# Attention scores from bf16 stacks of six terms in place of fp32 products, with a new order of steps

**Trace summary.** The page is one execution under the profiler, slowest core; times in us unless marked ns, Lnnn a source line. Parts: engine busy times, 40 slices in busy tenths (PEclk is TensorE's granted clock), DMA queues, the critical chain, the costliest instruction groups (busy, mean ns, idle before and its releaser), DMA issues.

```text
span 3978.9 us, 67585 instructions
## 1 busy us (share of the span) xinstructions
PE 3670.1 (92%) x27488; PEld 2588.5 (65%) x27488; DVE 1520.4 (38%) x4708; ACT 1307.0 (33%) x2337; POOL 783.6 (20%) x1099
## 2 busy tenths in 40 slices
PE   7999999999999999999999998898988889888898
PEld 4566666666666666666666666666666666666666
DVE  2233333333333333333333444444444444444442
ACT  2233333333332333333333333333333333333332
POOL 1111111211111111111211222222222222222210
PEclk7677868888786887878787899999999999999988
DMA  2000000000000000000000000000000000000000
GB/s 64 14 10 11 16 9 13 13 12 15 11 16 9 11 16 11 16 9 15 12 11 13 12 9 12 12 12 12 11 12 11 11 12 12 12 12 12 9 9 5
DMA packets 68435, 52.47 MB, mean 13 GB/s; under 512 B 7680, under 2 KB 67360, under 8 KB 67872
## 3 DMA queue, kind: packets, MB, share of 16 engines
q1 hardware_dynamic: 68128, 48.14, 5.1%
HBM read 12.98 MB, written 8.39 MB: 5 GB/s over the span
## 4 chain that ended last, share of the span: by engine, by line
PE 83%; ACT 4%; DVE 3%; SPq 3%; issue 3%; DMA 2%; POOL 2%; ACTq 0%; DVEq 0%; POOLq 0%
PE side L730 43%; PE pair L730 36%; PE side L741 4%; ACT probs_c L507 3%; SPq L287 2%; DMA c_queries<-max_t 2%; POOL probs_c L414 2%; DVE acc L707 1%; ACT hidden L527 1%; DVE y_b L695 1%; DVE lat_n L555 1%; DVE xm L675 1%; SPq L293 0%; DMA f_queries<-shift_f 0%; DVE maxima L658 0%
## 5 line engine op out<-in xcount | busy, mean ns | idle before, releaser
L658 DVE TENSOR_REDUCE maxima<-pair 128x4 f32<-128x1024 f32 (+1 forms) x384 | 470.0, 1224 | 714.9 <-PE pair L730 713.8
L730 PE MATMUL side<-xm_t,w 128*128 128x256 f32 x2048 | 635.5, 443 | 0.0
L527 ACT ACTIVATE hidden<-side,b 128x256 f32<-128x256 f32 x1024 | 424.1, 471 | 634.8 <-PE side L730 634.2
L730 PEld LDWEIGHTS side<-w,hidden 128*128 128x128 f32 x4096 | 549.9, 212 | 59.3 <-ACT hidden L527 42.0
L730 PE MATMUL side<-w,hidden 128*128 128x128 f32 x4096 | 571.9, 299 | 15.5 <-ACT hidden L527 15.0
L730 PE MATMUL pair<-c_keys,c_queries 8*128 8x256 f32 (+1 forms) x4096 | 546.8, 402 | 0.0
L507 ACT ACTIVATE probs_c<-pair 128x1024 f32<-128x1024 f32 x384 | 379.4, 1022 | 493.4 <-PE pair L730 493.4
L414 POOL TENSOR_SCALAR_AFFINE_SELECT probs_c<-probs_c 128x512 f32<-128x512 f32 (+1 forms) x384 | 302.5, 788 | 1211.4 <-ACT probs_c L507 1211.4
L695 DVE TENSOR_TENSOR y_b<-side,b 128x256 f32<-128x256 f32 x256 | 108.7, 425 | 987.8 <-PE side L730 987.8
L730 PEld LDWEIGHTS side<-xm_t,w 128*128 128x128 f32 x2048 | 411.2, 221 | 103.4 <-issue 55.5
L730 PEld LDWEIGHTS pair<-c_keys,c_queries 8*128 8x128 f32 x4096 | 356.8, 216 | 163.4 <-issue 136.5
(11 more groups left out here) (124 smaller groups left out, 3201.1 us busy)
## 6 DMA issues: line engine op xcount, KB each, us to landing
c_queries<-qk SPq DMA_DIRECT2D x128, 64.0 KB
c_keys<-qk SPq DMA_DIRECT2D x128, 64.0 KB
x_in<-in_x SPq DMA_DIRECT2D x32, 128.0 KB, 2.2
f_keys<-x_ct SPq DMA_DIRECT2D x64, 64.0 KB
f_queries<-x_ct SPq DMA_DIRECT2D x64, 64.0 KB
layer_out<-acc_out SPq DMA_DIRECT2D x32, 128.0 KB, 1.8
x_in<-layer_out SPq DMA_DIRECT2D x32, 128.0 KB, 3.2
out_x<-acc_out SPq DMA_DIRECT2D x32, 128.0 KB, 3.4
```

The lines of the kernel that those rows point to most:

```text
L527: last = nc.scalar.activation(hidden[:, e % 2, j, :], side(name, n)[:, i * T:(i + 1) * T], ACT.Relu, bias=b_1[:, e * J + j:e * J + j + 1])
L658: nc.vector.reduce_max(maxima[:, c, :].rearrange("p (i j) -> p i j", i=2)[:, :, j:j + nj], ps[:].rearrange("p i (j k) -> p i j k", j=nj), ...
L730: return nc.tensor.matmul(o, lhs_t, rhs, start=start, stop=stop, skip_group_check=over)
```

**Timings so far.**

| quantity | before |
|---|---|
| median of 3 runs | 3971.42 us (3945.45 to 3999.21) |
| profiled execution, its own time | 3980.6 us |
| its span, first to last instruction | 3978.9 us |
| PE busy | 3670.1 us (92%) |
| PE weight loads busy | 2588.5 us (65%) |
| DVE busy | 1520.4 us (38%) |
| ACT busy | 1307.0 us (33%) |
| POOL busy | 783.6 us (20%) |
| share of PE in the chain that ended last | 83% |
| mean granted TensorE clock | 0.839 of full speed |
| DMA packets | 68435, 52.47 MB |

**Task.**

```python
x = x + attn_a(layernorm(x))
x = x + ffn(layernorm(x), ...)
x = x + attn_b(layernorm(x), W)
x = x + ffn(layernorm(x), ...)
# attn_a: 16 heads of 8
x_centered = xh - jnp.mean(xh, axis=1, keepdims=True)
corr = jnp.einsum('bthd,bThd->bhtT', x_centered, x_centered)
out = jnp.einsum('bhtT,bThd->bthd', jax.nn.softmax(corr, axis=-1), xh)
# attn_b: one head of 128, band of 64
scores = jnp.einsum('bqd,de,bke->bqk', repr, W, repr)
probs = softmax(where(abs(q - k) > 64, -1e9, scores))
return repr + relu(probs @ repr)
# ffn: x = x + mla_attention(rmsnorm(x)); x = x + moe(rmsnorm(x))
# mla_attention: 16 heads of 8, q and k with rope, k and v from a 64-wide latent
scores = jnp.einsum('bhqd,bhkd->bhqk', q, k) / np.sqrt(HEAD_DIM)
attn = softmax(where(causal, scores, -inf))
# moe: argmax over 4 experts of width 512; all four are computed, one is kept
```

**Patch.** Queries and keys are each split into three bf16 parts: high, the rest's high (mid), and what is left (low). ACT makes the high and mid parts by copies, DVE makes the rests by subtraction (f_h, f_r, f_m, f_l for layer 1; qk_h, qk_r, qk_m, qk_l for the causal scores). The parts are written to DRAM in six slots, and read back as stacks of 48 rows for each head (49 with the shift row), so that one bf16 product sums six products of parts. The shift row and its partner are bf16 as well; the partner holds -1. There are three buffers of causal stacks in place of two, the causal stages run a round later, and the steps of every engine have a new order.

```diff
-KEYED = HD + 1
+Q_SLOTS = {"h": (0, 3, 1), "m": (3, 2, 1), "l": (5, 1, 1)}
+K_SLOTS = {"h": (1, 3, 2), "m": (0, 2, 4), "l": (2, 1, 1)}
+TERMS = 6
+DEEP = TERMS * HD
+KEYED = DEEP + 1
+RING = 3
...
-LAG = {"load": -1, "pre": 0, "first": 1, "pro": 2, "core": 3, "post": 4, "experts": 5}
+LAG = {"load": -1, "pre": 0, "first": 1, "pro": 2, "core": 4, "post": 5, "experts": 6}
...
-        ("pre", "f_mom f_rstd f_norm f_nat f_val f_xz xc xc_cp sqx hs sh fx fs bzt bt"),
+        ("pre", "f_mom f_rstd f_norm f_nat f_val f_xz xc xc_cp sqx hs sh f_h f_r f_m f_l fw fr fs bzt bt"),
-        ("pro", "p_mom p_rstd p_norm zt lat l_mom l_rstd l_norm q rq rqa lt k rk rka v qd kd"),
+        ("pro", "p_mom p_rstd p_norm zt lat l_mom l_rstd l_norm q rq lt k rk v qk_s qk_h qk_r qk_m qk_l qkw qkr"),
...
 ORDER_A = {
-    "pe": "cpv1 f0 cq0 cot1 f1 cq1 zt u0 f2 cq2 lat at u1 f3 cq3 q y u2 d0 f4 cq4 xc lt u3 fpv0 f5 cq5 k u4 d1 f6 xt fot0 "
-          "mt f7 v bzt hs u5 u6 d2 lg fpv1 ck0 ck1 bt u7 fot1 ck2 d3 ck3 cpv0 ck4 ck5 cot0",
-    "dve": "p_mom wtc1 cmax0 p_norm cmax1 cdiv1 f_mom cmax2 l_mom f_norm cmax3 l_norm y1 rq d0 cmax4 xc_cp wtf0 cmax5 rk d1 xm "
-           "fdiv0 d2 wtf1 route d3 fdiv1 wtc0 cdiv0",
-    "act": "f0 f1 zt u0 f2 at u1 f3 u2 f4 lt sqx u3 f5 u4 f6 xt mc v bzt sh f7 u5 u6 ck0 ck1 bt u7 ck2 ck3 ck4 ck5",
-    "pool": "p_rstd f_rstd l_rstd f_nat f_xz y_rms rqa acc rka csel0 csel1 csel2 xmid f_val csel3 csel4 csel5",
-    "sp": "xload qd fx kd md fs keep",
+    "pe": "f0 u0 cq0 f1 u1 u2 cpv1 f2 f3 zt d0 cot1 lat f4 f5 fpv0 cq1 xc cq2 lt u3 q at f6 k cq3 u4 f7 hs v cq4 u5 "
+          "y cq5 fpv1 fot0 d1 mt u6 u7 xt ck0 ck1 d2 ck2 fot1 lg ck3 d3 ck4 cpv0 bzt ck5 cot0 bt",
+    "dve": "p_mom cq0 p_norm f_mom wtc1 f_norm l_mom d0 l_norm cdiv1 wtf0 xc_cp cq1 cq2 rq cq3 rk f_r cq4 y1 qk_r f_l "
+          "wtf1 cq5 xm fdiv0 qk_l d1 d2 route fdiv1 wtc0 d3 cdiv0",
+    "act": "f0 u0 f1 u1 u2 f2 zt f3 f4 f5 lt u3 f_h sqx f6 at u4 sh f7 u5 qk_h v f_m mc qk_m u6 u7 xt ck0 ck1 ck2 ck3 "
+          "bzt ck4 bt ck5",
+    "pool": "p_rstd f_rstd l_rstd qk_s y_rms acc f_nat f_xz csel0 csel1 csel2 f_val csel3 xmid csel4 csel5",
+    "sp": "fw md qkw fr fs xload qkr keep",
 }
 ORDER_B = {
-    "pe": "cpv1 cq0 bs cot1 cq1 zt u0 cq2 lat at u1 cq3 bpt q y u2 d0 cq4 lt bra u3 cq5 k u4 d1 xt mt v u5 bzt u6 d2 lg bt "
-          "ck0 ck1 u7 ck2 d3 ck3 cpv0 ck4 ck5 cot0",
-    "dve": "p_mom wtc1 cmax0 p_norm bmax cdiv1 cmax1 f_mom cmax2 l_mom f_norm cmax3 l_norm y1 rq d0 cmax4 bra cmax5 rk d1 xm d2 "
-           "route d3 wtc0 cdiv0",
-    "act": "bexp zt u0 at u1 bpt u2 lt u3 u4 xt mc v bzt u5 u6 bt ck0 ck1 u7 ck2 ck3 ck4 ck5",
-    "pool": "p_rstd f_rstd l_rstd f_xz y_rms rqa acc rka xmid csel0 csel1 csel2 csel3 csel4 csel5",
-    "sp": "xload qd kd md keep",
+    "pe": "u0 bs cq0 u1 cpv1 zt u2 cq1 lat u3 cot1 d0 cq2 u4 bpt lt at cq3 q cq4 k cq5 d1 mt u5 u6 y v ck0 ck1 d2 "
+          "ck2 u7 ck3 bra xt ck4 cpv0 lg d3 bzt ck5 cot0 bt",
+    "dve": "p_mom f_mom bmax p_norm wtc1 cq0 l_mom cq1 l_norm cdiv1 d0 cq2 cq3 cq4 cq5 rq rk d1 y1 f_norm d2 xm qk_r "
+          "bra qk_l wtc0 route d3 cdiv0",
+    "act": "u0 u1 bexp zt u2 u3 u4 bpt lt at mc u5 u6 qk_h ck0 ck1 ck2 v u7 qk_m xt ck3 ck4 bzt bt ck5",
+    "pool": "p_rstd f_rstd l_rstd qk_s acc y_rms csel0 csel1 csel2 f_xz csel3 xmid csel4 csel5",
+    "sp": "xload md qkw keep qkr",
 }
-for _order in (ORDER_A, ORDER_B):
-    _order["dve"] = _order["dve"].replace("cmax", "cq")
-
-
...
+        stacks = {x: nc.dram_tensor(f"stack_{x}", (P, TERMS, T), BF16).ap() for x in ("fq", "fk", "cq", "ck")}
+        F_READS, C_READS = 16 * 6, 16 * 4
...
-            def spread(dst, src, done):
+            def write(stack, slots, parts, done):
+
+                for part in "hml":
+                    first, times, step = slots[part]
+                    sp.dma_start(stacks[stack][:, first:first + (times - 1) * step + 1:step, :],
+                                 parts[part].unsqueeze(1).to_broadcast([P, times, T])).then_inc(done, 16)
+
+            def read(dst, stack, done):
 
                 for i in range(2):
-                    sp.dma_start(dst[i * HALF:i * HALF + HD, :, :].rearrange("e j t -> e (j t)"),
-                                 src[i * HALF:(i + 1) * HALF, :]).then_inc(done, 16)
+                    sp.dma_start(dst[i * HALF:i * HALF + DEEP, :, :],
+                                 stacks[stack][i * HALF:(i + 1) * HALF, :, :].rearrange("(e j) s t -> s e j t", j=NJ)).then_inc(done, 16)
 
             def shift_rows(dst, src, done):
                 for i in range(2):
-                    row = i * HALF + HD
+                    row = i * HALF + DEEP
                     sp.dma_start(dst[row:row + 1, :, :].rearrange("r j t -> r (j t)"), src[i * NJ:(i + 1) * NJ, :]).then_inc(done, 16)
 
             def step(name, n):
@@ -301,36 +317,44 @@
                         sp.wait_ge(combined, E * (n - B + 3))
                     src = x_d[n] if n < B else mid_d[n - B]
                     sp.dma_start(x_in[:, n % 3, :, :], src).then_inc(x_loaded[n % 2], 16)
-                elif name == "fx":
-                    sp.wait_ge(xc_sb, n + 1)
+                elif name == "fw":
+                    sp.wait_ge(f_low, n + 1)
+                    if n:
+                        sp.wait_ge(f_ready, F_READS * n)
+                    write("fq", Q_SLOTS, {x: f_parts[x][:] for x in "hml"}, f_written)
+                    write("fk", K_SLOTS, {x: f_parts[x][:] for x in "hml"}, f_written)
+                elif name == "fr":
+                    sp.wait_ge(f_written, 16 * 6 * (n + 1))
                     sp.wait_ge(scores_f, 2 * G * n)
-                    spread(f_keys, x_ct[:, n % 2, :], f_ready)
-                    spread(f_queries, x_ct[:, n % 2, :], f_ready)
+                    read(f_queries, "fq", f_ready)
+                    read(f_keys, "fk", f_ready)
                 elif name == "fs":
                     sp.wait_ge(sh_sb, n + 1)
                     shift_rows(f_queries, shift_f[:], f_ready)
-                elif name == "qd":
-                    sp.wait_ge(q_added, n + 1)
-                    if n >= 2:
-                        sp.wait_ge(scores_k, 6 * (n - 1))
-                    spread(c_queries[:, n % 2, :, :], qk[:, 0, :], q_spread[n % 2])
-                elif name == "kd":
-                    sp.wait_ge(k_added, n + 1)
-                    spread(c_keys[:, n % 2, :, :], qk[:, 1, :], k_spread[n % 2])
+                elif name == "qkw":
+                    sp.wait_ge(qk_low, n + 1)
+                    if n:
+                        sp.wait_ge(qk_stacked[(n - 1) % RING], C_READS * ((n - 1) // RING + 1))
+                    write("cq", Q_SLOTS, {x: qk_parts[x][:, 0, :] for x in "hml"}, qk_written)
+                    write("ck", K_SLOTS, {x: qk_parts[x][:, 1, :] for x in "hml"}, qk_written)
+                elif name == "qkr":
+                    sp.wait_ge(qk_written, 16 * 6 * (n + 1))
+                    if n >= RING:
+                        sp.wait_ge(scores_k, 6 * (n - RING + 1))
+                    read(c_queries[:, n % RING, :, :], "cq", qk_stacked[n % RING])
+                    read(c_keys[:, n % RING, :, :], "ck", qk_stacked[n % RING])
                 elif name == "md":
                     sp.wait_ge(mt_sb, n + 1)
-                    shift_rows(c_queries[:, n % 2, :, :], max_t[:], m_spread)
...
-                    nc.gpsimd.tensor_tensor(x_mid[:, n % 3, :, :], before, att_f[:], ALU.add).then_inc(x_mid_done, 1)
+                    nc.gpsimd.tensor_tensor(x_mid[:, n % 4, :, :], before, att_f[:], ALU.add).then_inc(x_mid_done, 1)
...
-                elif name in ("rqa", "rka"):
-                    which, read, added, spread = ((0, q_read, q_added, q_spread) if name == "rqa" else (1, k_read, k_added, k_spread))
-                    pool.wait_ge(read, n + 1)
+                elif name == "qk_s":
+                    pool.wait_ge(q_read, n + 1)
+                    pool.wait_ge(k_read, n + 1)
                     if n:
-                        pool.wait_ge(spread[(n - 1) % 2], 32 * ((n - 1) // 2 + 1))
-                    nc.gpsimd.tensor_tensor(qk[:, which, :], rope_a[:, which, :], rope_b[:, which, :], ALU.add).then_inc(added, 1)
+                        pool.wait_ge(qk_rest_done, n)
+                    nc.gpsimd.tensor_tensor(qk[:], rope_a[:], rope_b[:], ALU.add).then_inc(qk_sum, 1)
...
+                elif name == "f_h":
+                    act.wait_ge(xc_sb, n + 1)
+                    if n:
+                        act.wait_ge(f_written, 16 * 6 * n)
+                    nc.scalar.copy(f_parts["h"][:], x_ct[:, n % 2, :]).then_inc(f_high, 1)
+                elif name == "f_m":
+                    act.wait_ge(f_rest, n + 1)
+                    nc.scalar.copy(f_parts["m"][:], x_rest[:]).then_inc(f_mid, 1)
+                elif name == "qk_h":
+                    act.wait_ge(qk_sum, n + 1)
+                    if n:
+                        act.wait_ge(qk_written, 16 * 6 * n)
```

(99 more changed lines are left out.)

25 lines of the change are left out of this document (11 added, 14 removed).

**Effect.** Faster: a run takes 32.7% less time than it did.

The kernel after the change takes 2670.76 us (2665.21 to 2681.01). The ratio to before is 0.6726, 95% interval 0.6676 to 0.6777, so it is 1301 us shorter. Of the page after: the span, the engines' busy time, the granted clock in 40 slices of the span, and the DMA queue.

A forecast was written before the change was run, and what follows sets the result against it. PE was taken to bound the kernel, busy 572.56 of 600 us in layer 1. Cheaper score products took off 806 us, new waits and saved gaps cancelled: 3971 - 806 = 3165 us, range 2980 to 3420.

The forecast's parts named there:

- 806 us: PE time the score products were to lose by going from fp32 records to bf16 products, 1363.1 to about 557 us.
- The rest of PE's work stays: On PE, all work other than the score products was taken to stay as it was, with no change in time.
- The score products at 557 us: On PE, bf16 score products: 393 us for 3072 of 256 columns plus 164 us for 2048 of 128.
- A product priced by its columns, whatever its rows: On PE, wide score products priced like bf16 mask products of 256 columns, 0.128 us each; narrow ones estimated at 0.08.
- New waits level with saved gaps: PE's new waits, some at f0 for layer 1 stacks, were put equal to savings from the new order's shorter idle gaps.
- The rival, PE waiting every round behind SP's list: PE waits 14 us in each of 64 rounds for stacks, losing the 806 us: about 4060 us; slower had 0.07.
- DMA load off the path: Stack packets, some 295,000, take about 880 us of all 16 DMA engines, under a third of the span, off the path.
- Added copies and subtractions have room: Four copies and four subtractions per item in layer 1, on ACT and DVE, which have room for them.

**Why the prediction was wrong.**

The main cause of the shorter time is that the score products became cheap: they take 971 us less of PE, counted without overlaps (916 us by their groups' busy times, 1363.1 against 446.8). The forecast had that direction and mechanism, and 806 us. The miss, 494 us between 3165 forecast and 2671 measured, is about what the clock gave back. An estimate, half the drop of PE's time at the lower level, puts that at 290 us in the other products and 195 us of the 971 (score products spent 437 us at that level before and 46 after), together 485 us. What is left of the score products' part, 776 us, is near the 806.

- **"The rest of PE's work stays": this step failed.** Products that the change does not touch lost 308 us, because they ran at the lower clock level less. By the trace they spent 15.5 us of a round of layer 1 and 6.5 us of one of layer 2 at that level, 32 x (15.5 + 6.5) = 704 us before, and 124 us after; half the difference is 290 us. With the fp32 products of the kernel before widened from 8 to 48 rows, the added 40 holding zeros against ones, the clock rose from 0.839 to 0.968 and the time fell from 3983 to 3431 us. With the new order and the old 8-row products the clock was 0.847, at PE 97% busy. So in the old kernel the few rows of the fp32 score products held the clock down, and the forecast had read "PE is busy" as "PE is at its speed". In the finished kernel the bf16 products do most of it even over few rows: with them cut to 8 rows the clock was still 0.917 and the time 2784 us, where the old fp32 products over 8 rows in the new order took 3676 us. Whether their type or their shorter stretches of work keep the clock up was not tested. The Trainium skill, page "TensorE: Matmul & The Clock Gate", section "What's actually happening", has the lower clock as the default state, and activity as what releases it. The trace agrees on two levels, 0.50 and 1.00 in its windows; but with the new order and the old products the clock was 0.80 in a stretch in which PE was busy 588.65 of 600 us, so busy time alone does not tell, and the measurement decides.
- **The score products at 557 us: mis-sized.** They measured 446.8 us: 0.103 us for a product of 256 columns (316.3 / 3072) and 0.064 for one of 128 (130.5 / 2048), where the mask products had given 0.128 and an estimate 0.08. Also, part of the 1363 us before was the lower clock: in the kernel with widened fp32 products, at 0.968, the same groups took 1133 us. The two errors work against each other, so it is luck that the 806 us came out near the 776 above.
- **A product priced by its columns, whatever its rows: borne out.** A bf16 group of 1024 products took 107.5 us over 9 rows and 108.4 us over 49. The Trainium skill, page "TensorE: Matmul & The Clock Gate", section "Why this matters for your kernels", says that a single product over 32 rows takes as long as one over 128; the two groups here agree with it for 9 and 49 rows. Six terms in one product cost PE no more time than one.
- **New waits level with saved gaps: right in sum, by luck.** PE's idle time went from 309 to 325 us. The forecast priced neither part, and both are large: layer 2 saved 4.9 us a round through the order; layer 1 lost 4.0 us, waiting for its stacks. The waits also cost clock behind them, which the forecast did not count.
- **The rival, PE waiting every round behind SP's list: real, at about a quarter of its price.** It was put at 14 us in each of 64 rounds, 896 us. PE waited 234.5 us for the layer 1 stacks, 5.95 us in a round from the middle of that layer, and 30.8 us for the row maxima of the causal scores. With the reads of the layer 1 stacks and the shift rows moved ahead of six writes in the list the time fell from 2671 to 2509 us.
- **DMA load off the path: the size was no limit, but the path missed in layer 1.** Forecast 880 us of all 16 engines for the new packets; the whole queue took 22.9% of 2679 us, 614 us. Yet in the chain that ended last SP's issues rose from 3% to 15% of the span and DMA from 2% to 8%: mostly the waits for the layer 1 stacks, where the forecast had said that some may show.
- **Added copies and subtractions have room: held.** DVE rose from 1520 to 1691 us and ACT from 1307 to 1368 us, both far below PE.

How the parts share the 32.7% depends on the order in which they are taken. From the kernel before: 48 rows 13.8 points, then bf16 stacks in their place (with the causal stages a round later and the layer 1 reads first in SP's list) 10.3, then the new order 8.7. Taken away from the finished kernel, the 40 further rows are worth only 2.7. The extra round for the causal stages was not tried by itself.

**What to carry to other kernels.**

Read the granted clock beside the busy share before you price anything: an engine that is 95% busy at a clock of 0.80 has time to give back without fewer instructions. Score products with a small contraction could here be widened from 9 to 49 rows at no cost in PE time (107.5 against 108.4 us), with zeros against ones or better with useful terms; in the fp32 kernel zeros against ones alone gave 13.8%. When products become cheaper, list again what their length used to cover: an in-order list of DMA issues that PE hardly waited for before (10.6 us in all at the layer 1 stacks) became a 6 us wait in each round of layer 1, and one moved entry gave 162 us.

**What the runs showed of the hardware.**

- With fp32 score products over 8 or 9 rows of PE the granted clock was 0.80 in a stretch of layer 1, and 0.98 with the same products over 48 or 49 rows, the added ones zeros against ones; PE was busy 95% and 93% of the stretch.
- With the fp32 products over 8 or 9 rows, 52 of 110 falls of the clock came with no idle time of PE in the 3 us before, and 78 of 112 with the new order. With 48 rows, or with bf16 products over 8 rows, there was idle time before every fall (47 and 31 falls).
- A wait of PE cost more than its length: after 5 us of waiting for stacks, 7 us ran at a clock of 0.53.
- Behind bf16 mask products over 64 rows, the weight load of an 8-row product started 0.53 us after the first mask product, that of a 48-row one 0.23 us after it.
- SP issued DMAs one after another, most at 0.4 to 0.8 us each, so 14 in a row made up 11.4 us of a 16.5 us chain, while over the whole execution the queue used 22.9% of the DMA engines.
- A packet took 22.9% x 16 x 2679 us / 346848 = 28 ns of an engine, against 5.1% x 16 x 3979 / 68128 = 48 ns before, when packets were larger on average (706 against 499 bytes).
